# Ten of the forty slot one-hot columns of each tile made by ScalarE, from distances

## The diff under test

ScalarE makes the last ten columns of each tile's one-hots. A new function `mark_slots` takes |slot − k| for k from 1 to 128 in ten small activations, waits for its own last one, and makes relu(1 − distance) for all ten columns in one. VectorE adds one wide sum (`slotf`) for their bias and compares 30 columns where it compared 40. `fill` waits for ScalarE's columns before its 31st matmul.

```diff
+SCALAR = 10
+VECTOR = COLS - SCALAR
+        slotf = carve([128, BOTH])
+        dist = carve([128, SCALAR, CELL], BF16)
...
                 for t in range(COLS):
+                    if t == VECTOR:
+                        pe.wait_ge(o_acol, n + 1)
...
+            def mark_slots(m, u, starting=False):
+
+                act.wait_ge(o_sf, m + 1)
+                if not starting:
+                    act.wait_ge(o_perm, m * 2 + (u - 1))
+                    act.wait_ge(o_acol, m * 2 + u)
+                elif u:
+                    act.wait_ge(o_acol, u)
+                for c in range(SCALAR):
+                    at = u * COLS + VECTOR + c
+                    d = act.activation(dist[:, c, :], col1[:], ACT.Abs, bias=slotf[:, at:at + 1], scale=-1.0)
+                d.then_inc(o_dist, 1)
+                act.wait_ge(o_dist, m * 2 + (u + 1))
+                act.activation(one_slot[u][:, VECTOR:COLS], dist, ACT.Relu, bias=ones[:, 0:1], scale=-1.0).then_inc(o_acol, 1)
...
                     for u in range(2):
                         totals(i * 4 + (2 * k + u + 6), u)
                         copy_ranks(i * 4 + (2 * k + u + 6), u)
+                        mark_slots(i * 2 + (k + 2), u)
                     store(i * 2 + (k + 1), 1 - k, bass.ds(i * 4 + (2 * k + 3), 2), bass.ds(i * 4 + (2 * k + 2), 2), i * 16 + 16)
...
+                if not starting:
+                    dve.wait_ge(o_acol, m * 2)
+                dve.tensor_tensor(slotf, slot0, oslot, ALU.add).then_inc(o_sf, 1)
                 a = step.did(dve.tensor_tensor(slot1, twice(slot0), twice(oslot), ALU.add))
                 step.after(a)
                 for u in range(2):
                     if not starting:
                         dve.wait_ge(o_perm, m * 2 + (u - 1))
-                    dve.tensor_tensor(pairs(one_slot[u]), columns(col1, CELL, COLS), along(slot1[:, u * COLS:(u + 1) * COLS], CELL), ALU.is_equal
-                                      ).then_inc(o_slot, 1)
+                    dve.tensor_tensor(pairs(one_slot[u][:, 0:VECTOR]), columns(col1, CELL, VECTOR),
+                                      along(slot1[:, u * COLS:u * COLS + VECTOR], CELL), ALU.is_equal).then_inc(o_slot, 1)
```

More of the change, by code:

```diff
@@ L451, in build @@
         o_slot = sem("sort_slots_ready")
+        o_sf = sem("sort_slots_wide_ready")
+        o_dist = sem("sort_slot_distances_ready")
+        o_acol = sem("sort_slots_ready_by_scalar")
         o_perm = sem("sort_slots_filled")
@@ L771, in sort_act @@
                     copy_ranks(2 * m + u + 2, u)
+                    mark_slots(m, u, m == 0)
                 if m:
@@ L788, in sort_act @@
             m = SORTS - 1
+            for u in range(2):
+                mark_slots(m, u)
             store(m - 1, 1, slice(2 * m - 1, 2 * m + 1), slice(2 * m - 2, 2 * m), 16 * (SORTS // 2))
```

## What the kernel has to compute

```python
def _L0(x, edge_index, ...):                  # two layers
    h = x @ W_enc.T + b_enc
    row, col = edge_index
    for l in range(2):
        m = relu(concat([h[row], h[col]]) @ msg_W1[l].T + msg_b1[l])
        m = m @ msg_W2[l].T + msg_b2[l]
        agg = segment_sum(m, col, num_segments=6250)
        upd = concat([h, agg]) @ upd_W[l].T + upd_b[l]
        h = layer_norm(h + upd, ln_g[l], ln_b[l])
    return h @ W_out.T + b_out

def _L1(x, edge_index, ...):                  # three layers
    inv_deg = 1 / max(segment_sum(ones, dst), 1)
    for i in range(3):
        agg = segment_sum(h[src], dst) * inv_deg
        h = agg @ Wl[i].T + bl[i] + h @ Wr[i].T       # relu after the first two
    return h
```

## Baseline

| what | value |
|---|---|
| time, median of 3 runs | 4074.35 us (4071.66 to 4075.82) |
| the profiled execution's own time | 4076.87 us |
| its span | 4075.1 us |
| sort of the edges, roughly 95 to 660 us of the span: VectorE, ScalarE, TensorE busy | 531.29, 184.13, 323.37 us of 565.00 |
| TensorE clock granted in that stretch, as a share of full speed | 0.72 |
| rest, 700 to 4075 us: VectorE, ScalarE, TensorE busy | 2300.84, 1752.57, 3080.88 us of 3375.00 |

### Profiler output for the unedited kernel

The page is one execution under the profiler, slowest core; times in us unless marked ns, Lnnn a source line. Parts: engine busy times, 40 slices in busy tenths (PEclk is TensorE's granted clock), DMA queues, the critical chain, the costliest instruction groups (busy, mean ns, idle before and its releaser), DMA issues.

```text
span 4075.1 us, 273319 instructions
## 1 busy us (share of the span) xinstructions
PE 3465.9 (85%) x109712; PEld 3135.7 (77%) x109712; DVE 2922.5 (72%) x8506; ACT 1979.8 (49%) x3687; POOL 1046.9 (26%) x1888
## 2 busy tenths in 40 slices
PE   3556565799999998699989999769999979998997
PEld 2444443799888887599978888658888879998996
DVE  5999998688666666688866666568888865556555
ACT  1233234355444445544444444466666655555554
POOL 1111113122222225422222222623333321121111
PEclk7777776899999999799999999779999989999999
DMA  3000002787666663477766666334444449967983
GB/s 61 7 6 6 6 5 69 206 218 220 199 186 186 193 187 83 105 215 215 215 180 191 182 192 181 66 93 149 148 149 148 148 139 276 273 200 212 272 276 112
DMA packets 456516, 629.11 MB, mean 154 GB/s; under 512 B 142108, under 2 KB 298260, under 8 KB 456433
## 3 DMA queue, kind: packets, MB, share of 16 engines
q1 hardware_dynamic: 422123, 597.49, 50.5%
q0 software_dynamic: 9600, 19.68, 2.6%
q10 hardware_dynamic: 24710, 10.93, 1.0%
HBM read 512.47 MB, written 115.42 MB: 154 GB/s over the span
## 4 chain that ended last, share of the span: by engine, by line
PE 72%; DVE 12%; issue 7%; ACT 3%; SPq 3%; DMA 1%; DVEq 1%; POOL 1%; ACTq 0%; POOLq 0%
PE psum L1176 24%; PE psum L1382 15%; PE psum L1369 10%; PE psum L1180 8%; PE psum L1194 8%; PE psum L1349 4%; DVE arena L867 1%; DVE AGGf L860 1%; DVE Hf L906 1%; PE psum L1357 1%; SPq L1039 1%; DVE Hf L854 1%; DVE AGGf L865 1%; PE psum L1581 1%; ACT AGGf L1788 1%
## 5 line engine op out<-in xcount | busy, mean ns | idle before, releaser
L1176 PE MATMUL psum<-tabf,arena 125*32 125x128 bf16 x60384 | 1416.3, 220 | 114.1 <-POOL arena L1109 53.9
L1176 PEld LDWEIGHTS psum<-tabf,arena 125*32 125x32 bf16 x60384 | 1237.8, 97 | 222.0 <-issue 148.1
L1180 PE MATMUL psum<-arena 96*32 96x128 bf16 x20928 | 1255.7, 222 | 35.9 <-issue 35.9
L1214 ACT ACTIVATE arena<-psum 128x512 f32<-128x512 f32 x1300 | 779.8, 600 | 983.1 <-PE psum L1180 980.7
L1180 PEld LDWEIGHTS psum<-arena 96*32 96x32 bf16 x20928 | 722.1, 96 | 61.8 <-issue 61.8
L1382 PE MATMUL psum<-tabr,cellr 125*125 125x256 f32 x5000 | 617.7, 283 | 35.8 <-DVE tabr L2024 35.8
L1382 PEld LDWEIGHTS psum<-tabr,cellr 125*125 125x125 f32 x5000 | 600.9, 187 | 36.2 <-issue 36.2
L1109 POOL COPY arena<-tabf 96x512 bf16<-96x512 bf16 x402 | 268.6, 669 | 1227.9 <-PE psum L1180 1169.9
L1231 DVE TENSOR_SCALAR arena<-arena,row 125x512 bf16<-125x512 bf16 x956 | 334.2, 350 | 322.3 <-PE psum L1180 268.5
L1194 PE MATMUL psum<-arena 128*32 128x129 f32 x10400 | 562.0, 277 | 2.0 <-issue 2.0
L1369 PE MATMUL psum<-tabf,arena 125*125 125x384 bf16 x2500 | 511.5, 327 | 0.0
(11 more groups left out here) (245 smaller groups left out, 4798.4 us busy)
## 6 DMA issues: line engine op xcount, KB each, us to landing
arena<-cells_kept SPq DMA_DIRECT2D x500, 315.0 KB
arena<-slots_turned SPq DMA_DIRECT2D x302, 384.0 KB
cells_kept<-arena SPq DMA_DIRECT2D x625, 126.0 KB
arena<-slots_turned SPq DMA_DIRECT2D x252, 288.0 KB
tabf<-slots_turned SPq DMA_DIRECT2D x100, 384.0 KB
arena<-slots_turned SPq DMA_DIRECT2D x50, 512.0 KB
tabf<-slots_turned SPq DMA_DIRECT2D x50, 512.0 KB
tabf<-rows_stacked SPq DMA_DIRECT2D x200, 96.0 KB
```

Source lines behind the costliest of these rows:

```text
L1176: pe.matmul(psCell[b][q:q + GW, g * D:(g + 1) * D], fr, rows, start=g == 0 and p == 0, stop=False, tile_position=(0, q), skip_group_check= ...
L1180: m = pe.matmul(psCell[b][q:q + GW, g * D:(g + 1) * D], toB[:, b, g * CELL + q:g * CELL + q + GW], cur[:, part_of(at), g, :], start=g == 0 ...
L1214: act.activation(msgs[:, SLOT[pos], :, 0:D], psCell[SLOT[pos]].rearrange("p (c d) -> p c d", d=D), ACT.Relu).then_inc(f_msg, 1)
```

## A guess before measuring

The prediction took the place of ScalarE's blocks in the sort, ahead of copies VectorE waits for, as decisive: two delays of 2.5 us less 0.3 kept, 4.7 us a pair, about 115 us, so 4190 us, between 4135 and 4250.

## On the chip

The edit cost 3.3% of the run time.

The changed kernel takes 4205.47 us (median of 4 runs, 4202.97 to 4208.61) against 4073.52 us before (4 runs): 1.0327 times as long, 95% interval 1.0314 to 1.0340, so about 132 us slower. The profiled execution after has a span of 4206.8 us.

What follows compares the result with a forecast made beforehand.

Steps and rivals of the forecast that it cites:

- A block takes 4.6 us.: ScalarE, per tile: ten activations over 128 elements at 0.25 to 0.44 us, a wait, one over 1280 at about 1.2 us.
- The first block overruns the slack before the second rank pick, 2.5 us.: Between first tile's rank copies and second tile's totals: 4.6 us plus about 1 us of TensorE stall against 3.1 us slack.
- The second block delays the keeping of slots, the second fill and the payload, 2.5 us.: Ahead of the first tile's store and keeping; VectorE's payload writes wait for the second fill, 463.5 against 461.0 us.
- Some 0.3 us a pair of the shorter compares is kept.: VectorE's compares: 1.4 us a pair removed, less about 0.25 us for the added sum; only some 0.3 us kept.
- The added sum: On VectorE, the added sum takes back about 0.25 us a pair from the shorter compares.
- 24 to 25 pairs at 4.7 us, 115 us.: Over the sort: two delays together 5 us a pair, less some 0.3 us kept, 24 to 25 pairs, about 115 us.
- The way to the other side, a block that fits the slack.: Small activations overlap, a block fits 3.1 us of slack, 1.2 us a pair is kept: 4045 us; chance of faster 0.06.

## Review

### Why the prediction was right

The measured 4205 us lies in the forecast range of 4135 to 4250, 15 us above the forecast 4190. The mechanism held; but some terms of the sum were off in size, one step failed, and two waits were added that don't add up, so it is in part luck that the sum came so near. The main cause of the 132 us is the one forecast: ScalarE's two blocks of 4.4 us a pair stand in its list ahead of the second tile's totals and rank copies and ahead of the keeping of slots, and lengthen a loop through ScalarE, TensorE and the payload that had slack before. It is the blocks' length at that place, not the hand-over of their columns: with the same blocks made and not used, and VectorE comparing all 40 columns again, the kernel took 4202.50 us; with four columns instead of ten at the same place and with the same hand-over, so that a block took 2.0 us, it took 0.9991 times the time of the kernel before.

Point by point:

- *A block takes 4.6 us.* Measured 4.4: ten activations 0.30 us apart and one of 1.36. The Trainium skill, page "ScalarE: Activation LUTs", section "What ACT_TABLE_LOAD costs", gives an activation 186 ns + 0.833 ns an element, 93 ns more for a bias read from memory, and 93 ns of overlap between neighbours. The trace agrees: 389 ns for one of 128 elements and 1362 ns for 1280, where an estimate from the page's figures gives 386 and 1345.
- *The first block overruns the slack before the second rank pick, 2.5 us.* The mechanism held; the size was too small. VectorE waited 3.2 us there in most pairs and 3.4 to 3.5 in the first three. The forecast took the stretch from the second tile's totals to its last rank copy as 4.0 + 1 us; it took 5.4, as TensorE, after 4.5 us of standing still, ran at a granted clock of 0.54 instead of 1.00.
- *The second block delays the keeping of slots, the second fill and the payload, 2.5 us.* VectorE waited 2.2 us there (53.0 us in 24 waits).
- *Some 0.3 us a pair of the shorter compares is kept.* This step failed: nothing was kept. With the columns made and not used and the full compares back, the sort ended at 753.3 us, to the tenth where it had ended with the short ones. The compares stand after the marking of cells, from which the chain goes on through TensorE. What they save turns into longer waits for rank copies: 16.9 us in all before the first picks, against 0.3 with the full compares, and 81.3 before the second picks, against 68.7. The forecast had the reason, that the rank copies end at about the moment at which VectorE is done, but no term for the first of these waits. The added sum, priced at 0.25 us, took 0.16.
- *24 to 25 pairs at 4.7 us, 115 us.* Measured 5.2 us in each of 24 steps, 125.6 us. The last pair's end, which the forecast did not count apart, added 4.9 us (7.5 to 12.4): both blocks there begin only at 740.7 us, with the last compares, and stand ahead of the keeping of slots.
- *The way to the other side, a block that fits the slack.* It was real, but only for short blocks: with a block of 1.4 us (the small activations left out) the sort ended 13.8 us earlier than before the change.

The forecast added VectorE's two waits as if they were separate costs. Its sum came out near, but the waits are two faces of one loop: with the blocks moved behind both tiles' rank copies the wait before the second pick went, that before the payload doubled, and the sort ended 29 us earlier than with the change; with two payload buffers in turn the wait before the payload went, those before the rank picks grew by 26 us, and the sort again ended 29 us earlier; with both, the kernel took 4130.87 us, still 1.0121 times as long as before, held by a loop through ScalarE and TensorE alone.

The Trainium skill, page "Perfetto Trace Analysis", section "Optimizing Scalar/DVE Operations", says that where VectorE is saturated, moving some work to ScalarE may make sense. In the trace of before VectorE was busy for 494 of 520 us of the sort (95 to 615 us) and ScalarE for 163, so the case looked made; after the change VectorE's busy time was 474 of 652 us (95 to 747 us), a little less work in a longer stretch. What decided here was where in ScalarE's list the work goes and whether it fits the slack there: the same blocks behind both tiles' rank copies cost 99 instead of 132 us, and blocks of 2.0 us at the change's own place cost nothing that can be told.

### What to carry to other kernels

An engine's idle share does not say that it has room at a given place: ask which copies of it others wait for behind that place, and how early those were. Here the idle two thirds of ScalarE held a slack of some 3 us a pair, enough for a block of 2.0 us and not for one of 4.4. And when one loop sets the beat, waits seen on another engine don't add up: take one away and much of it comes back elsewhere (here 51 of 81 us when the blocks stood behind both tiles' copies, 26 of 53 with two payload buffers), so find the loop in the chain of waits before counting.

### What the runs showed of the hardware

The stall of an engine cost more than its length: behind a TensorE wait of 4.5 us the same rank matmuls ran at a granted clock of 0.54 from 452.5 to 456.0 us, where they ran at 1.00 when the wait was 0.2 us, and the stretch from totals to the last rank copy took 5.4 instead of 4.0 us. With the blocks moved behind it, that stretch was back at 4.0 us. With four columns in place of ten, TensorE waited 2.12 us there, the granted clock was 1.00 from 446.7 to 449.3 us, and the stretch took 4.0 us too.

Granted clock (the column PEclk) in that stretch, of the changed kernel:

```profile
core 0: us, PE busy (x) PEld busy (x) DVE busy (x) ACT busy (x) POOL busy (x), PEclk, DMA share, GB/s
452.50:456.00 3.50, 3.37 (x23) 2.49 (x24) 1.94 (x10) 1.07 (x2) 2.21 (x6) 0.54 0.10 6
```

of the kernel before:

```profile
446.50:449.00 2.50, 2.48 (x34) 2.10 (x35) 2.32 (x4) 0.99 (x1) 0.00 (x0) 1.00 0.00 0
```

and of the kernel with the blocks behind both tiles' copies:

```profile
458.40:461.00 2.60, 2.58 (x37) 2.19 (x38) 2.41 (x3) 0.99 (x1) 0.00 (x0) 1.00 0.00 0
```
